# Feed-forward weights loaded into in_proj's places, and weight pieces turned behind the second convolution

## What was changed

It has two parts. In the first, the feed-forward's gate weights, three of the six chunks of its up weights and the first group's input get places inside wnt, two more chunks get the two buffers of the normalised input (xhT), and one (up, chunk 5) keeps a buffer in the third stage. All but that one are loaded by SP at the end of the attention stage, behind the last z projection; the down weights are issued once chunk 5 has landed. Since xhT now lives from the start of the program, the preparation of the weights has 7 row buffers instead of 8. In the second part the order within a step changes on three engines: pieces of the first chain are turned and evicted behind the second convolution instead of between the two halves of x, those of the second chain behind the second half of z (rep then follows y_out); three small turns of each tile (dt, B, scores) come apart over steps 6, 7 and 8; and VectorE does the eviction of x's turn (xj_ev) further ahead and that of rep (cec_ev) behind w_value.

```diff
@@ -227,7 +227,7 @@
     NR = NFT + KD
     c_zero, c_ld, c_one, i_ld = sem("c_zero"), sem("c_ld"), sem("c_one"), sem("i_ld")
-    NB, LAG = 8, 8
+    NB, LAG = 7, 8
     r_ld = [sem(f"r_ld{i}") for i in range(NB)]
     r_sq, r_mx, r_ln, r_rn, r_bf = (
         sem("r_sq"), sem("r_mx"), sem("r_ln"), sem("r_rn"), sem("r_bf"))
@@ -236,9 +236,22 @@
     cx_mm, cx_ok, a_exp, k_ok = sem("cx_mm"), sem("cx_ok"), sem("a_exp"), sem("k_ok")
     dg_ok, dg_st, wx_ok, z_ones = sem("dg_ok"), sem("dg_st"), sem("wx_ok"), sem("z_ones")
+    wnt = sbt("wnt", [128, KD * FP], BF16)
+    xhT = [sbt(f"xhT{i}", [128, KD * TILE], BF16) for i in range(2)]
+    NI = len(ISLS)
+    gu_ld = [sem(f"gu_ld{i}") for i in range(NI)]
+    xq_ld = [sem(f"xq_ld{i}") for i in range(3)]
+    UP_AT = {0: KD * FFI, 1: KD * (FFI + 512), 3: KD * (FFI + 1024)}
+    XQ_AT = KD * (FFI + 1024 + 256)
+    wgt_k = wnt[:, 0:KD * FFI].rearrange("p (k n) -> p k n", k=KD)
+    wuc = {c: wnt[:, o:o + KD * (ISLS[c][1] - ISLS[c][0])].rearrange("p (k n) -> p k n", k=KD)
+           for c, o in UP_AT.items()}
+    wuc[2], wuc[4] = (xhT[i][:].rearrange("p (k n) -> p k n", k=KD) for i in range(2))
     with ExitStack() as stk:
         sb = lambda name, shape, dt=F32: stk.enter_context(nc.sbuf_tensor(name, shape, dt))
-        wnt = sb("wnt", [128, KD * FP], BF16)
         wot = sb("wot", [128, H * 1024], BF16)
         cx = sb("cx", [128, NFT])
         convb = sb("convb", [128, NCT])
...
@@ -612,27 +624,33 @@
                 MM.append((("d", T), sp_ok, T + 1))
             elif step == 1:
                 MM.append((("bc", T), bcs_ok, T + 1))
+            elif step == 2:
+                TR.append((("dts", T), dts_ok, T + 1))
+            elif step == 3:
+                TR.append((("bj", T), bjn_ok, T + 1))
             else:
-                TR.append((("bj", T), bjn_ok, T + 1))
-                TR.append((("dts", T), dts_ok, T + 1))
                 TR.append((("sc", T), scm_ok, T + 1))
         tail_uses(-1, 0)
         TR.append((("qd", 0, 3), xnq_ok, 4))
-        for step in range(3):
+        for step in range(5):
             bcd_uses(0, step)
         for i in range(NP + 3):
             T = i // 8 + 1
             if i < NP:
                 MM.append((("x", i, 0), raw_ok, 2 * i + 1))
-            for n in w_first(i - 1):
-                TR.append((("w", n), wv_ok, n + 1))
             if 2 <= i < NP + 2:
                 TR.append((("x", i - 2), xj_ok, i - 1))
             if i < NP:
                 MM.append((("x", i, 1), raw_ok, 2 * i + 2))
             if i % 8 == 6 and T < NT:
                 bcd_uses(T, 2)
+            if i % 8 == 7 and T < NT:
+                bcd_uses(T, 3)
+            if i % 8 == 0 and 0 < i < NP:
+                bcd_uses(T - 1, 4)
+            for n in w_first(i - 1):
+                TR.append((("w", n), wv_ok, n + 1))
             for j in range(2):
                 if 1 <= i < NP + 1:
                     MM.append((("c", i - 1, j), xs_ok, 2 * i - 1 + j))
@@ -722,6 +740,13 @@
                     if T:
                         sync.wait_ge(bc_mm, T)
                     sync.dma_start(out=dgb[:], in_=dg_s[16]).then_inc(db_ld, 16)
+                def ffn_load(c):
+                    i0, i1 = ISLS[c]
+                    sync.dma_start(out=wgt_k[:, :, i0:i1], in_=wgT_v[:, :, i0:i1]
+                                   ).then_inc(gu_ld[c], 16)
+                    if c < 5:
+                        sync.dma_start(out=wuc[c], in_=wuT_v[:, :, i0:i1]).then_inc(gu_ld[c], 16)
                 u_load(0, 0)
                 u_load(0, 1)
@@ -754,10 +779,23 @@
                                         res_load(to, n)
                             if m < 2 and T < NT:
                                 u_load(T, 2 + m)
+                            if i == NP + 2:
+                                ffn_load(2 + m)
                     for n in w_second(i):
                         w_load(n, i)
                     for n in w_first(i + 1):
                         w_load(n, i + 1)
+                    if i == NP + 1:
+                        sync.wait_ge(z_mm, 2 * NP)
+                        for b in range(2):
+                            sync.wait_ge(w_st[b], 16 * 44)
+                        sync.wait_ge(xq_st[0], 16)
+                        ffn_load(0)
+                        sync.dma_start(out=wnt[:, XQ_AT:XQ_AT + D], in_=xnq_v[0]
+                                       ).then_inc(xq_ld[0], 16)
+                        ffn_load(1)
             @block.gpsimd
             def a_gpsimd(gpsimd):
@@ -1040,16 +1078,14 @@
                 qd_turn(0, 3)
                 bc_in(0)
                 bc_conv(0)
+                dt_turn(0)
                 bc_turn(0)
-                dt_turn(0)
                 scores(0)
                 for i in range(NP + 3):
                     T, to = i // 8 + 1, i // 8 - 1
                     p1, p2, p3 = i - 1, i - 2, i - 3
                     if i < NP:
                         x_in(i, 0)
-                    for n in w_first(i - 1):
-                        w_turn(n)
                     if i < NP:
                         x_in(i, 1)
                     if 0 <= p2 < NP:
@@ -1057,8 +1093,6 @@
                         x_turn(p2)
                     if 0 <= p1 < NP:
                         conv(p1, 0)
-                    if i % 8 == 6 and T < NT:
-                        bc_turn(T)
                     if 0 <= p2 < NP:
                         seg(p2, 1)
                     if i % 8 == 5 and T < NT:
@@ -1069,19 +1103,29 @@
                         dt_turn(T)
                     if 0 <= p3 < NP:
                         y_out(p3, 0)
+                    if i % 8 == 7 and T < NT:
+                        bc_turn(T)
+                    if i % 8 == 0 and 0 < i < NP:
+                        scores(T - 1)
                     if 0 <= p1 < NP:
                         conv(p1, 1)
-                    if i % 8 == 6 and T < NT:
-                        scores(T)
+                    for n in w_first(i - 1):
+                        w_turn(n)
                     if i % 8 == 3 and T < NT:
                         qd_turn(T, 3)
+                    if 0 <= p2 < NP and i % 8 != 2:
+                        z_in(p2, 1)
                     for n in w_second(i - 1):
                         w_turn(n)
-                    if 0 <= p2 < NP:
-                        z_in(p2, 1)
+                    if 0 <= p2 < NP and not w_second(i - 1):
                         rep(p2)
                     if 0 <= p3 < NP:
                         y_out(p3, 1)
+                    if 0 <= p2 < NP and w_second(i - 1):
+                        rep(p2)
+                    if 0 <= p2 < NP and i % 8 == 2:
+                        z_in(p2, 1)
                     if i % 8 == 4 and T < NT:
                         bc_in(T)
                     if 0 <= p2 < NP:
@@ -1316,8 +1360,6 @@
                         load_act_set(SET_SILU)
                     if i < NP:
                         raw_ev(i, 0)
-                    for n in w_first(i - 1):
-                        w_ev(n, i)
                     if i < NP:
                         raw_ev(i, 1)
                     if i % 8 == 2 and T < NT:
@@ -1328,12 +1370,15 @@
                         if j == 0 and i % 8 == 5 and T < NT:
                             bc_silu(T)
                         if j == 1:
+                            for n in w_first(i - 1):
+                                w_ev(n, i)
                             if i % 8 == 3 and T < NT:
                                 quanted(T, 3)
+                        if 0 <= p2 < NP:
+                            z_ev(p2, j)
+                        if j == 1:
                             for n in w_second(i - 1):
                                 w_ev(n, i)
-                        if 0 <= p2 < NP:
-                            z_ev(p2, j)
                         if j == 0 and i % 8 == 2 and T < NT:
                             row_squares(T, 1)
                     if i >= 2:
...
@@ -1630,6 +1675,8 @@
                         w_scale(n)
                     if 0 <= p3 < NP:
                         carry_on(p3)
+                    if 0 <= p2 < NP:
+                        xj_ev(p2)
                     for n in w_first(i):
                         w_recip(n)
                     if 0 <= p2 < NP:
@@ -1640,16 +1687,12 @@
                         w_divide(n, i)
                     for n in w_second(i):
                         w_amax(n)
-                    if 0 <= p2 < NP:
-                        xj_ev(p2)
                     for n in w_second(i):
                         w_scale(n)
                     for n in w_first(i):
                         w_binade(n)
                     for n in w_second(i):
                         w_recip(n)
-                    if i % 8 == 6 and T < NT:
-                        bjn_ev(T)
                     if i % 8 == 5 and T < NT:
                         dt_sum(T)
                     for n in w_first(i):
```

(44 more changed lines are left out.)

## What the kernel has to compute

```python
x = L0_attn_u                                  # (32, 2048, 1024) f32
xn = _layernorm(x, axis=-1)
x = x + attn(xn, ...) + ffn(xn, ...)

# attn (a Mamba2 block)
zxbcdt = einsum('bld,od->blo', layernorm(u), l2norm(in_proj_w)) * DIM ** (-0.5)
z, xBC, dt_raw = ...                           # 2048, 2048 + 64 + 64, 16 columns
xBC = silu(causal_conv4(xBC) + conv_b)         # x, B, C
y = _ssd_chunk_scan(x, softplus(dt_raw + dt_bias), -exp(A_log), B, C) + D * x
g = y * silu(z);  g = g * rsqrt(mean(g ** 2) + RMS_EPS) * rms_w
out = einsum('bld,od->blo', g, l2norm(out_proj_w))

# ffn, every linear with x and w rounded to FP4 in blocks of 16
h = silu(fp4_linear(x, w_gate)) * fp4_linear(x, w_up)      # 2816 wide
return fp4_linear(h, w_down)
```

## Where the time went without the edit

| | |
|---|---|
| median of 3 runs (lowest) | 4824.46 us (4817.38) |
| profiled execution | 4822.49 us, span 4820.8 us on the slowest core (others from 4800.9) |
| busy over the span | PE 90%, DVE 71%, ACT 47%, POOL 8% |
| attention stage, 400 to 1400 us | PE busy 896.74 of 1000 us, DVE 782.77, ACT 668.06, PEclk 0.97 |
| end of attention, start of the feed-forward, 2850 to 3000 us | PE busy 101.86 of 150 us |
| feed-forward, 3000 to 4820 us | PE busy 1810.93 of 1820 us, PEclk 1.00 |

### One profiled run, no edit

How to read it: one execution, slowest core, us unless ns; L and a number is a source line. 1 busy time by engine, 2 the same in 40 slices (tenths; PEclk the granted TensorE clock), 3 DMA queues, 4 the chain that set the end, 5 groups by cost and what they waited for, 6 DMA issues and landing times. The chain is left out here.

```text
span 4820.8 us, 94987 instructions; the slowest of 8 cores (4800.9 to 4820.8 us)
## 1 busy us (share of the span) xinstructions
PE 4328.0 (90%) x27504; PEld 2239.1 (46%) x27504; DVE 3405.9 (71%) x8190; ACT 2255.9 (47%) x3622; POOL 367.9 (8%) x688
## 2 busy tenths in 40 slices
PE   3479889989998989898989959999999999999999
PEld 3234444444444444444444424555555555555554
DVE  6677787878777877787778626666666666666665
ACT  6466666666666666666666412222222222222222
POOL 4101111101111111011111100000000000000000
PEclk9989999999999999999999979999999999999999
DMA  7212222222231223122212233111111111111111
GB/s 212 79 54 92 83 76 78 96 72 80 85 93 59 92 79 96 53 94 81 91 54 83 67 120 114 45 45 45 45 45 45 45 45 45 45 45 45 45 45 36
DMA packets 165573, 342.61 MB, mean 71 GB/s; under 512 B 26560, under 2 KB 76992, under 8 KB 163792
## 3 DMA queue, kind: packets, MB, share of 16 engines
q1 hardware_dynamic: 135760, 255.25, 16.9%
q0 software_dynamic: 23072, 75.52, 4.6%
q10 hardware_dynamic: 6240, 5.77, 0.4%
HBM read 230.95 MB, written 103.42 MB: 69 GB/s over the span
## 5 line engine op out<-in xcount | busy, mean ns | idle before, releaser
L896 PE MATMUL mm<-xhT,wnt 128*128 128x512 bf16 (+1 forms) x4352 | 1053.0, 388 | 0.0
L1773 PE MATMUL p_g<-wgt,xq 128*128 128x512 bf16 (+1 forms) x3072 | 674.4, 363 | 49.5 <-DMA xq<-s_xnq 41.0
L1833 ACT COPY hqT<-p_h 128x512 bf16<-128x512 bf16 (+1 forms) x384 | 211.4, 551 | 1050.9 <-PE p_h L1808 1050.9
L1781 PE MATMUL p_u<-wut,xq 128*128 128x512 bf16 (+1 forms) x3072 | 673.0, 362 | 0.0
L896 PEld LDWEIGHTS mm<-xhT,wnt 128*128 128x128 bf16 (+1 forms) x4352 | 413.8, 100 | 452.1 <-issue 39.8
L1795 PE MATMUL p_d<-wdt,hqT 128*128 128x512 bf16 x2816 | 620.9, 380 | 0.9 <-ACT hqT L1833 0.9
L1845 DVE TENSOR_TENSOR hb<-p_u,gs 128x512 f32<-128x512 f32 (+1 forms) x384 | 247.5, 644 | 380.0 <-PE p_u L1781 326.9
L863 PE MATMUL mm<-wot,gbuf 128*128 128x512 bf16 x2048 | 460.6, 379 | 0.0
L1781 PEld LDWEIGHTS p_u<-wut,xq 128*128 128x128 bf16 x3072 | 301.1, 98 | 310.0 <-issue 3.6
L1795 PEld LDWEIGHTS p_d<-wdt,hqT 128*128 128x128 bf16 x2816 | 276.0, 98 | 321.8 <-issue 4.7
L1773 PEld LDWEIGHTS p_g<-wgt,xq 128*128 128x128 bf16 x3072 | 284.9, 98 | 284.4 <-issue 54.9
(11 more groups left out here) (173 smaller groups left out, 6082.4 us busy)
## 6 DMA issues: line engine op xcount, KB each, us to landing
ub<-u SPq DMA_DIRECT2D x64, 512.0 KB, 4.5
dg<-s_dg SPq DMA_DIRECT2D x128, 256.0 KB, 2.8
res<-u SPq DMA_DIRECT2D x128, 256.0 KB, 3.4
s_part<-res POOLq DMA_DIRECT2D x128, 256.0 KB, 3.2
ptb<-s_part SPq DMA_DIRECT2D x64, 512.0 KB, 3.2
out<-ptb SPq DMA_DIRECT2D x64, 512.0 KB, 2.9
wld<-in_proj_w SPq DMA_DIRECT2D x33, 512.0 KB, 5.9
s_xnq<-xnqs POOLq DMA_DIRECT2D x64, 256.0 KB, 3.4
```

The lines of the kernel that those rows point to most:

```text
L896: i = tensor.matmul(ps[0:rows, :], wnt_k[:, k, ft * 128: ft * 128 + rows], xhT[T % 2][:, k * TILE:(k + 1) * TILE], start=(k == 0), stop=(k ...
L1773: i = tensor.matmul(p_g[g % 2][:, 0:i1 - i0], x[:, k * 128:(k + 1) * 128], wgt[:, k * FFI + i0: k * FFI + i1], start=(k == 0), stop=(k == ...
L1781: i = tensor.matmul(p_u[g % 2][:, 0:i1 - i0], x[:, k * 128:(k + 1) * 128], wut[:, k * FFI + i0: k * FFI + i1], start=(k == 0), stop=(k == ...
```

## On the chip

Run time went down by 0.8%.

The changed kernel takes 4781.25 us against 4824.46 us before, a ratio of 0.992 (95% interval 0.9898 to 0.9943): 0.8% faster. It is outside the predicted range of 4672 to 4765 us. They stand beside core 5 before (4820.8 us), which is the core of the rows ahead of the prediction. Core 5 is the slowest of the four cores of that die (4769.0 to 4791.5 us).

What follows compares the result with a forecast made beforehand. TensorE was taken to bound both stages, so the gain was its idle time removed: 4824 less 32 for the loads, less 85 for the turns, plus 2 for row buffers, gave 4709 us; predicted 4710 us, between 4672 and 4765 us.

Steps and rivals of the forecast that it cites:

- The loads: Switch from attention to feed-forward: weight loads issued behind the last z projection, some 50 us earlier, were to gain 32 us.
- The feed-forward's start: First gate product, at 2889.6 us before the change, was to come near 2862 us with the early loads.
- The row buffer: Preparation of the weights: seven row buffers instead of eight might cost 2 us.
- The turns: Attention steps: pieces turned behind the second convolution would have their values ready, gaining about 85 us of waits.
- these 162 us: TensorE's attention-stage waits: x's turn 109 us, w_turn 29 us, B's turn 23 us; about 85 us was to be gained.
- The wait of y for VectorE's gbuf: Attention steps: this wait of 26 us was expected to stay.
- Rep, close behind a piece: Attention steps: rep would stand close behind a second piece's eviction, one reason for gaining only about 85 us.
- The strongest way to no gain: Attention steps: ptr and VectorE set the pace, waits only move, residual tiles queue; near 4825 us, within 2% at 0.27.
- 78% busy: VectorE's busy share; its chains were to end some waits later, one reason for gaining only about 85 us.

## Afterwards

### Why the prediction was wrong

The prediction was 4710 us: 32 us from loading the feed-forward's weights early, 85 us from the new order of the steps, and 2 us lost to one row buffer fewer.

**The loads: right.** With the early loads alone the kernel took 0.9935 of the time before (0.9906 to 0.9964), about 31 us less. In the trace of the changed kernel the first down product comes 52.3 us behind the last output projection, after 87.7 us before: 35.4 us. The feed-forward's start was forecast at 2862 us. With the early loads alone it came at 2863.7 us on core 5, in the changed kernel at 2873.0, mostly because the attention stage ended 7 us later there. In the gap of 17.3 us that is left ahead of it VectorE waits 10.4 us for the last residual tile, which was queued behind two weight loads; no weight was waited for afterwards. The row buffer was sized rightly too: the first turn of the attention stage starts at 164.3 instead of 161.7 us.

**The turns: wrong.** "Of these 162 us I expect about 85 to be gained" is the step that failed. All 162 us of waits did go, as described. But with the new order alone, loads and row buffers as before, the kernel took 1.0019 of the time before (0.998 to 1.0057): nothing gained. This is the main cause of the missed 71 us: the waits did not go away, they moved behind other evictions, and TensorE did the same work more slowly behind them. In 13 tiles of one core the new order alone took 15.9 us of waiting away and put 17.7 us of busy time on. With the 85 us at nothing the forecast's sum would have been 4794 us; the early loads alone took 4785.9 to 4793.1 us, the whole change 4781.25. The two parts in turn.

The first: the waits went elsewhere. PE's waits from 400 to 2800 us were 238.4 us before and 219.8 after, 19 us less and not 85. I followed the one bank ptr for x's turn and asked whether the piece's value was ready; I did not ask which use stood ahead of the piece in its new place. In steps 7 and 8 of a tile that is the turn of B and the scores, whose evictions VectorE did only behind six or more steps of the two quantising chains and y_ev: w_turn now waits 68.7 us for them. The wait of y for VectorE's gbuf, forecast to stay at 26 us, grew to 49.7. Rep, close behind a piece, waits 37.8 us (this had been forecast, without a price), and the projection in step 2 27.2 us for ScalarE, which is late there with the row statistics of the next tile: that lateness had been hidden in x's turn. The run shows how much of it was the order: with the two evictions moved ahead on VectorE, and nothing else, the changed kernel took 4725.3 us, 56 us less, with a ratio of 0.9813 to the time before. That is 60 us less than with the early loads alone (4785.9 us): the 85 us were forecast for an order that, with these two evictions where the change had put them, gave nothing, and with both further ahead gave about 60.

The second: the clock. The forecast counted only waits. With the new order alone TensorE was busy 1915.4 us for 13,381 products that had taken it 1897.7 us before, at a granted clock of 0.96 instead of 0.98. With the two evictions moved ahead in the changed kernel about as much came back: over 13 tiles of another core 18.8 us of busy time and 21.7 us of waiting. The trace of the changed kernel shows it product by product; an entry in brackets is the idle time ahead of the work:

```profile
1516.40 1.89 PE L934 MATMUL mm<-xhT,wnt 128*128 128x512 bf16 x8
...
1522.64 0.38 PE L1018 MATMUL ptr<-identb,qd 128*128 128x128 bf16 x4 [2.25 <-DVE scm L1524]
1522.86 3.15 PE L934 MATMUL mm<-xhT,wnt 128*128 128x512 bf16 x8
```

Eight products of a projection take 1.89 us ahead of the wait for the scores' eviction and 3.15 us behind it. In the next view the columns are the stretch, its length, the busy time of PE, PEld, DVE, ACT and POOL, the granted clock, and the DMA's share and rate.

```profile
1476.00:1479.20 3.20, 0.02 (x1) 0.05 (x2) 3.01 (x7) 3.17 (x5) 1.97 (x5) 0.96 0.35 82
1479.40:1482.60 3.20, 3.20 (x21) 1.52 (x19) 3.10 (x6) 2.20 (x7) 0.00 (x0) 0.53 0.00 0
...
1519.00:1523.00 4.00, 1.68 (x13) 0.79 (x13) 3.79 (x8) 0.82 (x2) 0.00 (x0) 1.00 0.39 119
1523.70:1527.00 3.30, 3.30 (x18) 1.73 (x16) 1.02 (x2) 0.95 (x3) 0.75 (x1) 0.54 0.87 311
```

Behind the 3.3 us in which TensorE waited for VectorE's gbuf, and behind the 2.25 us of w_turn for the scores, the next 3.3 us ran at 0.53 and 0.54 of full clock, so near the lower of its two levels, 1.2 instead of 2.4 GHz. The Trainium skill says in TensorE: Matmul & The Clock Gate, Part 1, that "the default state is throttled, and activity releases the throttle"; this trace agrees, with 0.53 and 0.54 right behind the two idle stretches.

Counted over the 13 tiles from the third on, on core 5, no step 7 and no step 8 had a stretch at half clock before; after the change 12 and 13 of them have one, with the new order alone 11 and 11, and with the two evictions ahead none and five. So the half clock came with w_turn's waits of 2.5 us in the mean (68.7 us, 28 times) and went with them. The waits of x's turn that they replaced were 1.5 us in the mean (109.2 us, 72 times). No run varied the length of a wait by itself, so more than this is not shown.

**The strongest way to no gain was half right.** It said that ptr and VectorE set the pace of a step, so that the waits only move to rep and to w_turn, and that the residual tiles queue behind the weight loads. The waits did move, though w_turn's came in two steps of eight and not in all, and the loads gained in spite of the queue. Its chance of 0.27 for within 2% was too little: VectorE was read as 78% busy, a mean over steps that differ. It is busy 13.6 of the 13.8 us of step 7 before and 11.9 of 18.3 in step 6. In steps where it is nearly full a wait taken away can come back later. With y's eviction put ahead of the sums of dt in step 5, step 5 fell from 18.6 to 15.5 us and step 6 grew from 14.0 to 16.9; with the scores' eviction ahead, y waited 40.1 us for the carried state instead. But it need not come back: with the eviction of B's turn ahead in step 7, that step fell from 16.4 to 12.6 us. So the pace was set in good part by the order of VectorE's work and not only by its amount. What the kernel would gain with all these places settled together was not measured.

### What to carry to other kernels

When a use of a shared PSUM bank is moved, read who stands ahead of it in its new place, and where in its engine's order that one's eviction is: a 0.28 us copy at the wrong place in VectorE's order made TensorE wait 2.4 us in every tile, and put ahead of six other steps, together with the scores' eviction, it shortened that step by 3.8 us. Judge by the busy share of each step of the cycle, not by that of the stage: where the second engine is nearly full, ask for each wait of the first what the second will do later for having done this sooner. And count a wait together with the clock behind it: here the new order took 15.9 us of waiting out of 13 tiles and paid 17.7 us of busy time for it.

### What was not expected of the hardware

With the new order alone TensorE waited 15.9 us less in 13 tiles and was busy 17.7 us longer with the same products, at a clock of 0.96 instead of 0.98, so that less waiting made a stage that was no shorter. And a long wait was not always followed by the lower clock. Behind w_turn's wait for bjn, the eviction of B's turn, 12 of 13 tiles of the changed kernel have a stretch at half clock on core 5. The one at 1499.5 us has none, with a wait of 2.56 us, where that of 1661.9 us has one, with a wait of 2.49 us; its step is 15.1 us long and the others 16.2 to 16.8. Why it was spared these runs do not show. Both steps, columns as above:

```profile
1499.50:1514.60 15.10, 12.54 (x95) 6.47 (x93) 14.30 (x34) 9.20 (x14) 1.22 (x3) 1.00 0.14 45
1661.90:1678.70 16.80, 14.28 (x96) 6.88 (x94) 15.12 (x36) 9.02 (x14) 1.22 (x3) 0.90 0.13 40
```
